# Graph attention over gathered rows: some gathers as 0/1 matmuls, with smaller blocks and one buffer of sums

## What was changed

- Steps are single edge tiles (806 a layer where there were 830), in blocks of 8. Each step has its own sum, and there is one buffer of node sums.
- In the first block of every group of 64 steps GpSimd gathers only 2 steps. TensorE makes the other 6: for each of the 25 node tiles a 0/1 matrix of 128 x 768 says which source number equals which node number, and it is multiplied with that node tile of the table, which lies in SBUF as three bf16 parts (high, middle, lowest). That is 25 x 3 x 6 = 450 bf16 matmuls of 128x128 by 128 x (128 + heads) a group.
- ScalarE builds 17 of the 25 matrices of a group with two activations each, and VectorE 8 with one comparison each. ScalarE copies the finished rows into the ring.
- TensorE's share for the next group is spread over its program of this group: 5 matrices in the scoring, then 3, 2, 3, 2, ... after the blocks.
- The node stage before each layer splits its product into the three parts. The buffers of `raw` and `values` are single. `row_pointers` follows the new steps.

```diff
-UNIT_TILES = EDGE_TILES // 2
-REAL_STEPS = 2 * (UNIT_TILES + NODE_TILES - 1)
-U = 16
+REAL_STEPS = EDGE_TILES + NODE_TILES - 1
+U = 8
+AIDED = 6
+HOTS = 5
+AHEAD_HOTS = 5
+PART_HOTS = (3, 2, 3, 2, 3, 2, 3, 2)
...
         def _(pool):
-            for s in range(REAL_STEPS):
-                if s >= SLOTS and s % U == 0:
-                    pool.wait_ge(product, (min(s + U, REAL_STEPS) - SLOTS) // 2)
-                pool.indirect_dma_start(m.ring[:, s % SLOTS, 0:F + H], None, m.d_table[H],
-                                        bass.IndirectOffsetOnAxis(ap=m.src[:, s:s + 1], axis=0)).then_inc(rows_in[s % SLOTS // U], 16)
+            for b in range(BLOCKS):
+                if b * U >= SLOTS:
+                    pool.wait_ge(product, min((b + 1) * U, REAL_STEPS) - SLOTS)
+                for s in gathered(b):
+                    pool.indirect_dma_start(m.ring[:, s % SLOTS, 0:F + H], None, m.d_table[H],
+                                            bass.IndirectOffsetOnAxis(ap=m.src[:, s:s + 1], axis=0)).then_inc(rows_in[s % SLOTS // U], 16)
...
+            def hot_on_act(g, hi):
+                wait_for_hot(act, g, hi)
+                away = m.aid_far[far[0] % 2]
+                act.activation(away, m.aid_rows[g % 2], ACT.Abs, bias=m.low_tile[:, hi:hi + 1]).then_inc(far_known, 1)
+                far[0] += 1
+                act.wait_ge(far_known, far[0])
+                act.activation(hot_of(g, hi), away, ACT.Relu, bias=1.0, scale=-1.0).then_inc(hot_act, 1)
+
+            def take_aided(g):
+                act.wait_ge(hot_used, (g + 1) * NODE_TILES)
...
+                    act.copy(rows, m.ps[3][:, n * 512:n * 512 + PER_BANK * W].rearrange("p (s f) -> p s f", f=W)[:, :, 0:F + H]).then_inc(aid_taken, 1)
...
+            def aid(g, his):
...
+                for hi in his:
+                    pe.wait_ge(hot_dve if made_by_dve(g, hi) else hot_act, made(g, hi))
...
+                    for part, third in enumerate(m.thirds):
+                        for k in range(AIDED):
+                            mm = pe.matmul(ps_aid[k], hot_of(g, hi)[:, k * P:(k + 1) * P], third[:, hi, 0:F + H],
+                                           start=(hi == 0 and part == 0 and k % PER_BANK == 0), stop=(hi == NODE_TILES - 1 and part == 2 and k % PER_BANK == PER_BANK - 1))
+                    mm.then_inc(hot_used, 1)
...
                     for s in steps_of(b):
-                        u = s // 2
-                        if s % 2 == 0 and u % UNITS % PER_BANK == 0 and sum_bank(u) >= SUM_BANKS:
-                            pe.wait_ge(summed, bank_end(sum_bank(u) - SUM_BANKS))
-                        mm = pe.matmul(sum_slot(u), m.onehot[b % 2][:, s % U, :], m.ring[:, s % SLOTS, :],
-                                       start=(s % 2 == 0), stop=(s % 2 == 1))
-                        if s % 2:
-                            mm.then_inc(product, 1)
+                        if s % U % PER_BANK == 0 and s >= U:
+                            pe.wait_ge(summed, bank_end(s - U))
+                        pe.matmul(sum_slot(s), m.onehot[b % 2][:, s % U, :], m.ring[:, s % SLOTS, :],
+                                  start=True, stop=True).then_inc(product, 1)
+                    aid(g + 1, part_of[b * U % GROUP // U])
...
-                    to = sums[u % 2][:, bass.ds(j, 1), :].rearrange("p a f -> p (a f)")
-                    dve.tensor_tensor(to, to, sum_slot(u), ALU.add).then_inc(summed, 1)
...
+                    to = m.acc[:, bass.ds(j, 1), :].rearrange("p a f -> p (a f)")
+                    dve.tensor_tensor(to, to, sum_slot(s), ALU.add).then_inc(summed, 1)
...
                 for b in blocks_of(g):
                     message(b)
                     onehot(b)
+                    if g + 1 < GROUPS:
+                        hot_on_dve(dve, g + 1, part_of[b * U % GROUP // U][-1])
```

More of the change, by code:

```diff
@@ L60 @@
 DEPTH = 4
-ARENA = 31312
+ARENA = 32896
 F16 = mybir.dt.float16
 BF16 = mybir.dt.bfloat16
+assert AHEAD_HOTS + sum(PART_HOTS) == NODE_TILES and len(PART_HOTS) * U == GROUP and AIDED % PER_BANK == 0
 assert CHUNKS % 2 == 0 and CHUNK % DEPTH == 0 and EDGE_TILES % 2 == 0
@@ L164, in allocate @@
     m.idx_row = sb("step_j_rows", [8, P], I32)
-    m.j_regs = [nc.vector.alloc_register(f"unit_j{k}") for k in range(UNITS)]
-    m.cj_row = sb("count_unit_col", [1, CG * P], I32)
-    m.iota_cols = sb("iota_cols", [P, CCOLS], F16)
+    m.j_regs = [nc.vector.alloc_register(f"unit_j{k}") for k in range(REGS)]
+    m.tile_low = sb("node_number_middle", [P, NODE_TILES])
+    m.low_tile = sb("middle_node_number", [P, NODE_TILES])
     m.b2_col = sb("b2_column", [P, 1])
@@ L175, in allocate @@
     at += 2 * U * P
-    m.raw = [m.arena[:, at + h * 8 * P:at + (h + 1) * 8 * P] for h in range(2)]
-    at += 16 * P
+    m.raw = m.arena[:, at:at + 8 * P]
+    at += 8 * P
     words = len(MASKS) * P // 2
@@ L182, in allocate @@
     at += 2 * P
[L183 to L186, removed]
+    m.values, m.alpha, m.ahead, m.back = (m.arena[:, at + h * 4 * P:at + (h + 1) * 4 * P].rearrange("p (q e) -> p q e", e=P) for h in range(4))
+    at += 16 * P
     m.lane = m.arena[:, at:at + 4 * P]
     at += 4 * P
-    m.acc_odd = m.arena[:, at:at + NODE_TILES * W].rearrange("p (j f) -> p j f", f=W)
-    assert at + NODE_TILES * W <= ARENA
+    words = NODE_TILES * W // 2
+    m.thirds = [m.arena[:, at + i * words:at + (i + 1) * words].bitcast(BF16).rearrange("p (j f) -> p j f", f=W) for i in range(3)]
+    at += 3 * words
+    words = AIDED * P // 2
+    m.aid_rows = [m.arena[:, at + h * words:at + (h + 1) * words].bitcast(F16) for h in range(2)]
+    at += 2 * words
+    m.aid_far = [m.arena[:, at + h * words:at + (h + 1) * words].bitcast(F16) for h in range(2)]
+    at += 2 * words
+    m.aid_hot = [m.arena[:, at + h * words:at + (h + 1) * words].bitcast(BF16) for h in range(HOTS)]
+    at += HOTS * words
+    assert at <= ARENA
     base = 6 * BLK * P
@@ L244, in allocate_weights @@
     w["L0_W2T"] = m.arena[:, late + 4 * P:late + 8 * P].rearrange("p (c f) -> p c f", f=F)
-    assert late + 8 * P <= ARENA
+    late += 8 * P
+    for n in EARLY:
+        w[n] = m.arena[:, late:late + P]
+        late += P
+    assert late <= 4 * 8 * LANES + 17 * P
     for n in VECTORS + PLAIN:
-        if n not in ("L0_gnn_b2", "L0_W1T"):
+        if n not in ("L0_gnn_b2", "L0_W1T") + EARLY:
             w[n] = ctx.enter_context(nc.sbuf_tensor("w_" + n, [P, a[n].shape[1]], F32))
@@ L320, in step_tables @@
     at = 6 * T
-    unit, odd, t_of, j_of, j_cap, unit_i, odd_i = (m.big[:, at + i * G:at + (i + 1) * G] for i in range(7))
-    at += 7 * G
+    step, t_of, j_of, j_cap = (m.big[:, at + i * G:at + (i + 1) * G] for i in range(4))
+    at += 4 * G
     ones = m.big[:, at:at + P]
@@ L1132, in attend @@
     counted = m.ps[1][:, 3 * P:4 * P]
+    ps_aid = [m.ps[3][:, t // PER_BANK * 512 + t % PER_BANK * W:][:, 0:F + H] for t in range(AIDED)]
     SPREAD, AHEAD, BACK = range(3)
@@ L1154, in slots, with gathered, landed, bank_end @@
         return m.ring[:, lo % SLOTS:lo % SLOTS + n, :]
[L1156 to L1165, removed]
-        return m.ps[bank // 2][:, at:at + W]
+    def gathered(b):
+        return steps_of(b)[AIDED if b * U % GROUP == 0 else 0:]
+    def landed(b):
+        per_round = U - AIDED if b * U % GROUP == 0 else U
+        return 16 * (b * U // SLOTS * per_round + len(gathered(b)))
+    def bank_end(s):
+        lo = s // U * U
+        return min(lo + min((s % U // PER_BANK + 1) * PER_BANK, U), REAL_STEPS)
+    def sum_slot(s):
+        bank = 3 + s % U // PER_BANK
+        at = bank % 2 * 512 + s % U % PER_BANK * W
+        return m.ps[bank // 2][:, at:at + W]
+    by_dve = set()
+    part_of = []
+    for n in PART_HOTS:
+        lo = part_of[-1][-1] + 1 if part_of else AHEAD_HOTS
+        part_of.append(range(lo, lo + n))
+        by_dve.add(part_of[-1][-1])
+    def made_by_dve(g, hi):
+        return hi % 2 == 1 if g == 0 else hi in by_dve
+    def made(g, hi):
+        return sum(made_by_dve(k, h) == made_by_dve(g, hi) for k in range(g + 1) for h in range(NODE_TILES if k < g else hi + 1))
+    def hot_of(g, hi):
+        return m.aid_hot[(g * NODE_TILES + hi) % HOTS]
+    def wait_for_hot(eng, g, hi):
+        n = g * NODE_TILES + hi
+        if n >= HOTS:
+            eng.wait_ge(hot_used, n - HOTS + 1)
+        if n == g * NODE_TILES or g == 0 or hi in by_dve:
+            eng.wait_ge(aid_rows_in[g % 2], 16 * (g // 2 + 1))
+    def hot_on_dve(dve, g, hi):
+        wait_for_hot(dve, g, hi)
+        odd = lambda view: view.rearrange("p (a e) -> p a e", a=3)
+        dve.tensor_scalar(odd(hot_of(g, hi)), odd(m.aid_rows[g % 2]), m.tile_low[:, hi:hi + 1], None, ALU.is_equal).then_inc(hot_dve, 1)
     def halves(view):
@@ L1202, in _ @@
         def _(act):
+            far = [0]
+            def hot_on_act(g, hi):
[7 more added lines that the diff above has]
+                act.wait_ge(hot_used, (g + 1) * NODE_TILES)
+                if g >= 2:
```

(65 more changed lines are left out.)

160 lines of the change are left out of this document (92 added, 68 removed).

## The program it belongs to

```python
h = (x @ W).reshape(n, H, C)
a_s = jnp.einsum('nhc,hc->nh', h, att_src)
a_d = jnp.einsum('nhc,hc->nh', h, att_dst)
e = leaky_relu(a_s[src] + a_d[dst], 0.2)
m = segment_max(e, dst)
p = exp(e - m[dst])
denom = segment_sum(p, dst)
alpha = p / (denom[dst] + 1e-16)
out = segment_sum(h[src] * alpha[:, :, None], dst)
```

## The kernel as it stood

| | |
|---|---|
| median of 3 runs | 5606.96 us (5602.93 to 5616.06) |
| the profiled execution | 5607.27 us, its span 5605.3 us |
| VectorE busy | 2887.9 us (52%) |
| GpSimd busy | 2536.5 us (45%) |
| TensorE busy, matmul | 2062.2 us (37%) in 10326 records |
| ScalarE busy | 395.0 us (7%) |
| stretch 1310 to 2570 us (layer 1): GpSimd, VectorE, TensorE, ScalarE busy | 789.12, 495.54, 336.20, 31.33 us |
| granted TensorE clock, mean there | 0.57 |

### Profiler output for the unedited kernel

How to read it: one execution, slowest core, us unless ns; L and a number is a source line. 1 busy time by engine, 2 the same in 40 slices (tenths; PEclk the granted TensorE clock), 3 DMA queues, 4 the chain that set the end, 5 groups by cost and what they waited for, 6 DMA issues and landing times. The chain is left out here.

```text
span 5605.3 us, 43647 instructions
## 1 busy us (share of the span) xinstructions
PE 2062.2 (37%) x10326; PEld 1439.1 (26%) x10326; DVE 2887.9 (52%) x8674; ACT 395.0 (7%) x880; POOL 2536.5 (45%) x2652
## 2 busy tenths in 40 slices
PE   0278887881223232323122232323321223232234
PEld 0133333441113232222112222322220222222233
DVE  6699996232244444437424444445571344343458
ACT  0032222000000000000000000000010000000002
POOL 4100000006666666561566566566337566666640
PEclk8599999995556555556555555655555556555566
DMA  3011110332222222220222222222112222222210
GB/s 96 16 62 62 62 62 42 144 144 59 51 52 55 49 56 51 54 49 13 50 54 52 54 54 52 55 54 57 28 36 56 46 52 55 52 55 50 58 30 12
DMA packets 123919, 307.21 MB, mean 55 GB/s; under 512 B 48179, under 2 KB 66847, under 8 KB 119970
## 3 DMA queue, kind: packets, MB, share of 16 engines
q0 software_dynamic: 84768, 176.49, 14.2%
q1 hardware_dynamic: 38914, 128.22, 6.8%
HBM read 251.37 MB, written 53.15 MB: 54 GB/s over the span
## 5 line engine op out<-in xcount | busy, mean ns | idle before, releaser
L1178 POOL DMA_INDIRECT work<-table,lane_src x2490 | 2375.0, 954 | 1363.3 <-issue 737.8
L1275 PE MATMUL psum<-work 128*128 128x136 f32 x4980 | 912.5, 334 | 1568.3 <-issue 1138.9
L1275 PEld LDWEIGHTS psum<-work 128*128 128x128 f32 x4980 | 818.9, 237 | 1666.1 <-issue 1658.0
L1630 POOL DMA_INDIRECT spread<-node_spread,node_pos_first x75 | 74.3, 991 | 1396.9 <-DVEq L1555 1221.9
L1415 DVE TENSOR_TENSOR work<-work,psum 128x136 f32 x621 | 183.6, 296 | 899.0 <-remote 731.9
L867 DVE TENSOR_SCALAR work<-iota_cols,work 128x400 f16<-128x400 f16 x1568 | 516.6, 329 | 0.0
L839 PE MATMUL psum<-work 128*128 128x448 f16 x2100 | 457.3, 356 | 11.6 <-DMA work<-counts 11.0
L1415 DVE TENSOR_TENSOR node_sums<-node_sums,psum 128x136 f32 x624 | 183.8, 295 | 510.4 <-remote 340.2
L866 DVE TENSOR_SCALAR work<-iota_cols,work 128x128 f16<-128x128 f16 x1568 | 407.6, 260 | 7.7 <-PE psum L894 4.4
L894 PE MATMUL psum<-work 128*128 128x400 f16 x1568 | 343.2, 343 | 133.6 <-DVE work L867 133.2
L1396 DVE TENSOR_TENSOR work<-work,psum 128x2048 f32<-128x2048 f32 (+1 forms) x156 | 355.0, 2275 | 33.0 <-DVE work L1388 20.1
(11 more groups left out here) (329 smaller groups left out, 2086.4 us busy)
## 6 DMA issues: line engine op xcount, KB each, us to landing
work<-table,lane_src POOLq DMA_INDIRECT x2490
counts<-work SPq DMA_DIRECT2D x14, 2800.0 KB, 8.4
work<-counts SPq DMA_DIRECT2D x14, 2800.0 KB
work<-spread SPq DMA_DIRECT2D x78, 256.0 KB
work<-masks SPq DMA_DIRECT2D x78, 128.0 KB
spread<-work SPq DMA_DIRECT2D x1, 3584.0 KB
table<-node_table SPq DMA_DIRECT2D x10, 330.0 KB
masks<-work SPq DMA_DIRECT2D x1, 1792.0 KB
```

The lines of the kernel that those rows point to most:

```text
L1178: pool.indirect_dma_start(m.ring[:, s % SLOTS, 0:F + H], None, m.d_table[H], bass.IndirectOffsetOnAxis(ap=m.src[:, s:s + 1], axis=0)).then ...
L1275: mm = pe.matmul(sum_slot(u), m.onehot[b % 2][:, s % U, :], m.ring[:, s % SLOTS, :], start=(s % 2 == 0), stop=(s % 2 == 1))
L1630: pool.indirect_dma_start(m.d_spread, bass.IndirectOffsetOnAxis(ap=m.pos_first[:, j:j + 1], axis=0), m.spread[:, j, :], None).then_inc(m.s ...
```

## Expected

The prediction took each group's serial path of scoring, then messages, products and sums, not gathers, to bound the kernel. A net +20 us for each of 39 groups, 780 us, gave 6400 us, range 5400 to 8200.

## On the chip

Slower: a run takes 11.2% more time than it did.

The changed kernel takes 6250.76 us (median of 10 runs, 6243.4 to 6259.82) against 5616.62 us for the kernel before (10 runs, 5578.95 to 5655.02) on the same chips. The ratio is 1.1124, with a 95% interval of 1.1091 to 1.1158. The profiled execution took 6251.91 us, its span is 6250.1 us. The mean granted TensorE clock rose from 0.65 to 0.765.

The account below looks back on a forecast made before the run.

Parts of the forecast that it names:

- The saved gathers are mostly off the path: In GpSimd's gathers: 102 of 830 a layer go, 306 x 1.25 = 380 us, mostly not on the path that ends a group.
- 450 matmuls between the blocks lengthen the message part: Added bf16 matmuls take 45 to 65 us of TensorE a group, four fifths queued between blocks, ahead of awaited products.
- about 55 us: Predicted length of a group's message part, up from some 20 us at full speed; perhaps 15 hide in existing waiting.
- The net of 20 us a group: Predicted loss in each group after hiding and savings: +20 us, over 39 groups 780 us.
- the sum: The prediction's added total: 39 groups x 20 us = 780 us, giving 6400 us.
- TensorE's slow stretch: Near a group's end TensorE waits 2.41 us before a single record, unnamed in the trace; 29 us a group, 1138.9 us.
- If the slow waits grow with the number of instructions, over 8000 us: Slow case: TensorE's unnamed waits grow with its instruction count, about threefold, and the time passes 8000 us.
- The slow stretches go away when TensorE is kept at work: Fast case: work between the blocks ends TensorE's slow stretches; a group falls to 92 to 95 us, near 5430 us.
- They look like slow delivery of TensorE's instructions: Reading of TensorE's unnamed waits near a group's end, 1138.9 us in all: its instructions arrive slowly.
- twice as many sums at 9.4 us a group less a few us for rescaling: On VectorE: sums go from 32 to 64 a group, 9.4 us more; one buffer less to rescale returns a few us.

## Afterwards

### Why the prediction was right in its range and direction, and which step missed

The prediction said 6400 us, 5400 to 8200, and slower with a chance of 0.71. Measured were 6250.76 us, 11.2% slower than before. The range is 2800 us wide, and that the middle came within 150 us is in part luck: two errors of opposite sign, told below, cancel for the most part.

The main cause is that TensorE does not get through its added matmuls at speed, and its signals reach the other engines late, while GpSimd gathers. Making six of every 64 steps on TensorE costs 697 us: with TensorE's help taken out and the same six gathers of 64 left out for nothing, the kernel took 5553.91 us and not 6250.76 us. Some 310 us of that come at the starts of the three layers, where one bf16 matmul takes 2.8 us while the ring of 128 steps is being filled, and some 397 us between a layer's first and last copy of coefficients (spans of the profiled executions, which differ by 706 us). That the gathers slow TensorE is shown by two runs: with GpSimd held back, 450 of the matmuls took 28.22 us, where beside the gathers they took 184 us, and with a quarter of the gathers the unnamed waits before the 17,550 matmuls fell from 1244.6 to 112.5 us and a group from 112 to 73 us. That the 397 us inside the groups are all of this kind is argued: the second run also takes away GpSimd's own time, and no run has all of the gathers and the matmuls at speed.

Point by point:

- "The saved gathers are mostly off the path": this step failed. I saw GpSimd stand with a full ring and took its time to be free. In the kernel without TensorE's help, leaving out the six gathers of 64 as well gave 290 us (5843.82 to 5553.91 us), all that they take: 234 gathers less, 1.25 us each, 292 us. GpSimd's waiting did not grow by it (808 and 806 us). A group is gathers plus a pause: 80 + 16 us before, 72.5 + 38.7 us after. A reading that fits, and that was not tested apart: TensorE crawls for as long as gathers run, and the pause is the time it needs once they stop.
- "450 matmuls between the blocks lengthen the message part": right in kind. I put their size at 0.1 to 0.15 us each. Undisturbed they took 0.063 us at a granted clock of 0.92 and 0.12 us at 0.50; inside the blocks it was about 0.2 us (some 9 of 11.8 us for 45 of them). The message part of "about 55 us" was also short of its own terms: 20 us, four fifths of 45 to 65 us, and 9.4 us less a few come to at least 60 us. The net of 20 us a group was mis-sized: it was 9 us for each of the 36 spacings between copies (325 us). The first spacing of each layer became shorter, 112, 116 and 112 us after 158, 146 and 160; the other 33 grew by 14 us on average.
- The starts of the layers were not in the sum, and they are half of the loss: 289 us between a layer's first gather and its first copy of coefficients, and 37 us ahead of layer 1's first gather. These 37 us are there before the node stage: the GCN layer's last matmuls end at 1269.4 us and not at 1234.0 us, and why is not shown. TensorE's slow stretch was named, but read as a thing at a group's end; the start, where GpSimd fills the ring without a pause and 450 matmuls wait to run, was the worst place for it. The sum was 455 us too high inside the groups (780 against 325 us) and 320 us too low outside.
- "If the slow waits grow with the number of instructions, over 8000 us": they grew far less than that. With one bf16 part of three they were 1163.9 us for 5,850 matmuls, with all parts 1244.6 us for 17,550, and 1138.9 us for the 4,980 f32 records of the kernel before.
- "The slow stretches go away when TensorE is kept at work": no, they are cut into pieces, one in most blocks. The clock did go up, from a mean of 0.65 to 0.765, and the long stretch at a group's end is gone; but the f32 products took 342 ns each where they had taken 334 ns, and the unnamed waits are not for the clock: at a granted clock of 0.51 the crawl took 2.8 us a matmul, and at 0.50 eighteen in a row took 0.12 us each.
- "They look like slow delivery of TensorE's instructions": the traces speak against it as far as blocks of instructions go. In the changed kernel a packet of 16 KB for TensorE landed at 1405.6 us, in the middle of layer 1's crawl, and the crawl went on at 2.8 us a matmul for 100 us more; at 1512.41 us TensorE was at speed again, 7 us before the next packet at 1519.7 us. And the signals of matmuls that are on record as done came late: ScalarE's wait until TensorE had used the second 0/1 matrix ended at 1422.80 us, while the 18 matmuls with it stand before 1354.80 us.
- Smaller steps, blocks of 8 and one buffer of sums, with the later start of layer 1, cost 222 us by themselves (5843.82 us with TensorE's help alone taken out, against 5621.45 us), of which 32 us lie outside the groups, and this after 72 gathers fewer. The sum had twice as many sums at 9.4 us a group less a few us for rescaling; at some 5 us a group, an estimate, that is 195 us, near the 204 us inside the groups. The nearness proves nothing, as no run takes these changes apart.

Put together: +222 us for the structure, -290 us for the saved gathers, +697 us for making the rows is 629 us, against 634 us measured (the kernel before had a median 5 us lower in that comparison).

The Trainium skill, page "Runtime: NRT & Kernel Launch", section on instruction fetch mechanics, says that a straight stream of instructions is fetched ahead in 16 KiB blocks, and that this is mostly hidden. The packets agree in size (3.38 MB in 206), and no wait for one shows in the crawl: TensorE was back at speed 7 us before the next one landed. The page "DMA: Bandwidth & Descriptors" of the Trainium skill, section on queues, rings and completion order, has the refill of instructions on the same 16 DMA engines as the data, which take turns by packet; that would make the two meet, but no run here shows that they do.

Open stays the mechanism itself. That no instruction packet is on record from 1425 to 1510 us, in the middle of the crawl, and two of 16 KB from 1510 to 1530 us, does not prove late delivery: with the gathers held back one landed every 7.4 us (1358.4, 1365.8, 1373.2 us), in which TensorE did some 128 matmuls, and a crawling TensorE needs few. A reading that fits, and that was not tested: TensorE runs ahead (42 matmuls) until something fills that its matmuls and its signals both wait for while gathers run, such as the way of the signals out of the engine. Nor was it tried whether GpSimd's issuing or the rows that the DMA engines move hold it up, or what part the profiler's own records play in these rows.

### What to carry to other kernels

An engine that waits with a full ring is not free of cost: take out its work for nothing and time that, before giving the work to another engine. Before adding instructions to an engine that shares its time with a stream of gathers, look for single records with 1 to 3 us of unnamed waiting before each, and expect the new ones to run at that pace wherever the gathers run without a pause. The worst place is where a ring is first filled; in this case the crawl followed the queued work when that work was moved. Compare also when a matmul is on record with when the engine that waits for it goes on: here a signal between two lots of added matmuls came 80 us late, and came in 0.56 us without them.

### What the runs showed of the hardware

- TensorE took 2.8 us for one 128x128 by 128x132 bf16 matmul and its weight load while GpSimd's gathers ran back to back (from 1356.0 to 1491.6 us: DMA engines 25% busy, 54 GB/s, granted clock 0.51), and 0.063 us without them at a granted clock of 0.92. The first 42 matmuls of such a stretch ran at 0.11 us each.
- In the crawl the engines that waited for TensorE went on long after the matmuls stood on record: VectorE and ScalarE 50.4 us apart for 18 matmuls each, and VectorE 80.55, 78.79 and 80.67 us after it had begun to wait for two transposes. With no added matmuls in the queue the same wait was 0.56 us beside the same gathers.
- The crawl outlasted the last gather: TensorE was at speed again 17 to 21 us later in the changed kernel, by 17 us later where the gathers were held back at first, and 5 to 8 us later where only 32 gathers had run. Its length followed the time in which gathers ran more than the number of instructions.
